# Four reorderings in a two-layer transformer megakernel: attention's last steps, the projection in gather-and-sum, the input stage's low parts, the scan's constants

**Profiler page.** One profiled execution on the slowest core, in us unless ns is written; L12 is line 12 of the kernel. 1 busy time (PEld: TensorE's weight loads), 2 busy tenths in 40 slices (PEclk: granted clock), 3 DMA queues, 4 the chain that ended last, 5 costly groups with the idle time before them and its releaser, 6 DMA issues. The chain is left out here.

```text
span 2973.0 us, 37174 instructions
## 1 busy us (share of the span) xinstructions
PE 2357.0 (79%) x11883; PEld 1549.7 (52%) x11883; DVE 2115.4 (71%) x2698; ACT 1201.5 (40%) x1946; POOL 1700.0 (57%) x945
## 2 busy tenths in 40 slices
PE   6985999995999999997666777338867776885886
PEld 5763444442878777874224565225525533552553
DVE  5576677772555555554656666679989999999998
ACT  2110434343444444542212555335534444453443
POOL 0005730002777777775760234378878877887886
PEclk9995999997999999998778988669978987997999
DMA  6726346534888787886892332589858876976772
GB/s 246 243 107 145 83 117 157 140 100 159 266 260 264 260 268 261 258 269 229 290 314 91 114 139 96 171 267 228 229 165 226 218 202 184 245 227 160 224 202 70
DMA packets 312098, 586.71 MB, mean 197 GB/s; under 512 B 32098, under 2 KB 131698, under 8 KB 307107
## 3 DMA queue, kind: packets, MB, share of 16 engines
q1 hardware_dynamic: 281442, 514.47, 57.2%
q0 software_dynamic: 24672, 67.27, 7.9%
q10 hardware_dynamic: 5856, 3.41, 0.5%
HBM read 458.70 MB, written 126.22 MB: 197 GB/s over the span
## 5 line engine op out<-in xcount | busy, mean ns | idle before, releaser
L2044 POOL TENSOR_TENSOR scan_inp<-in_lo,in_hi 128x2048 f32<-128x2048 f32 x128 | 583.7, 4561 | 168.3 <-DVE scan_kept L2156 157.5
L2022 ACT ACTIVATE scan_decay<-in_lo,scan_a 128x512 f32<-128x512 f32 x512 | 351.5, 688 | 250.3 <-DVE scan_state L2156 187.4
L2076 PE MATMUL scan_ug_ps<-scan_xc,scan_tern_ug 128*128 128x256 f32 x2048 | 303.8, 306 | 131.2 <-DVE scan_h L2177 131.2
L2076 PEld LDWEIGHTS scan_ug_ps<-scan_xc,scan_tern_ug 128*128 128x128 f32 x2048 | 279.1, 208 | 197.5 <-issue 196.3
L993 POOL TENSOR_TENSOR moe_gu_lo<-moe_gu_in,moe_gu_hi 128x2048 fp32r<-128x2048 f32 x64 | 295.3, 4613 | 80.7 <-ACT moe_gu_hi L1083 80.6
L753 ACT ACTIVATE att_probs<-att_st_ps 128x1024 f32<-128x1024 f32 (+1 forms) x192 | 154.8, 810 | 303.1 <-PE att_st_ps L677 208.0
L2168 DVE TENSOR_TENSOR scan_out<-scan_state,in_hi 128x512 f32<-128x512 f32 x384 | 257.5, 670 | 3.1 <-ACT top_w L2000 1.9
L2156 DVE TENSOR_TENSOR_SCAN scan_state<-scan_decay,top_w,scan_inp 128x512 f32<-128x512 f32 x192 | 241.6, 1280 | 8.9 <-ACT scan_decay L2022 6.0
L983 POOL COPY moe_index<-moe_tokens_of 128x2 uint32 (+1 forms) x64 | 71.8, 1122 | 305.8 <-DVE moe_tokens_of L1117 305.8
L780 DVE TENSOR_REDUCE att_top<-att_s_ps 128x1 f32<-128x512 f32 (+3 forms) x256 | 147.9, 589 | 121.5 <-PE att_s_ps L658 65.6
L2156 DVE TENSOR_TENSOR_SCAN scan_state<-scan_decay,scan_inp 128x512 f32<-128x512 f32 x192 | 229.8, 1219 | 5.9
(11 more groups left out here) (260 smaller groups left out, 5490.3 us busy)
## 6 DMA issues: line engine op xcount, KB each, us to landing
scan_tern_ug<-tern SPq DMA_DIRECT2D x128, 512.0 KB, 6.9
moe_gu_in<-in_w_gate SPq DMA_DIRECT2D x64, 512.0 KB
moe_gu_in<-in_w_up SPq DMA_DIRECT2D x64, 512.0 KB
moe_d_in<-in_w_down SPq DMA_DIRECT2D x64, 512.0 KB, 3.5
y_rows<-moe_y SPq DMA_DIRECT2D x64, 512.0 KB, 5.5
in_lo<-m_dt SPq DMA_DIRECT2D x128, 256.0 KB, 6.0
in_lo<-m_u SPq DMA_DIRECT2D x128, 256.0 KB, 9.1
scan_tern_down<-tern SPq DMA_DIRECT2D x128, 256.0 KB, 5.7
```

What stands on the lines that cost most here:

```text
L2022: nc.scalar.activation(decay[:, Q % 2], dtb[:, d % 2, j], ACT.Exp, scale=a_sb[:, CG * d + j, g:g + 1]).then_inc(decay_done, 1)
L2044: nc.gpsimd.tensor_tensor(inp[:, k % 2], ub[:, d % 2], bc[:, (n * SG + g) % BCS, 0, :].unsqueeze(1).broadcast_to([P, CG, CH]), ALU.mult).t ...
L2076: mm = nc.tensor.matmul(ug_ps[:, which], tern_ug[:, F % 4, which, P * k:P * (k + 1)], xc[:, part, k, SUB * sub:SUB * (sub + 1)], start=(k ...
```

**Old kernel.**

- Time, median of 3 runs: 2973.21 us (2971.43 to 2984.84)
- Profiled execution: its own time, its span: 2974.78 us, 2973.0 us
- Busy over the span: PE 79%, PEld 52%, DVE 71%, ACT 40%, POOL 57%
- Attention: last store issued, first load of the experts' stage issued: 707.73 us, 713.47 us
- Gather-and-sum: last gather issued, end of VectorE's work: 1551.54 us, 1591.05 us
- DMA share in 20 us slices of 1400 to 1560 us: 0.96, 0.76, 0.94, 1.01, 0.79, 1.01, 0.88, 0.93
- DMA share at 1560 to 1580 us: 0.18
- Input stage: VectorE's first and last work: 1597.86 us, 1927.67 us
- Input stage, 1660 to 1740 us: PE busy, DVE busy: 61.13 us, 52.74 us of 80 us
- Scan stage: first scan: 1951.90 us

**Task.**

```python
xn = layernorm(x)
x = x + attention(xn, Wqkv, bqkv, Wo, bo) + moe(xn, gate_w, w_gate, w_up, w_down)   # 16 heads; 64 experts, top 8
xn = layernorm(x)
x = x + mamba(xn, in_proj_w, conv_w, conv_b, x_proj_w, dt_proj_w, dt_proj_b, A, D, out_proj_w) \
      + ternary_ffn(xn, W_up, W_gate, W_down)
# mamba, with 1024 channels and 16 states:
x, gate = split(xn @ in_proj_w.T)
xt = silu(causal_conv4(x) + conv_b)
ts, B, C = split(xt @ x_proj_w.T)
dt = softplus(ts @ dt_proj_w.T + dt_proj_b)
state = state * exp(dt * A) + dt * B * xt      # along the tokens
y = (state @ C + xt * D) * silu(gate)
return y @ out_proj_w.T
```

**Change tried.** In attention, SyncE stores the rounded weights ahead of the turn's output, and the reciprocal is made in two halves, the first as soon as its sums are there. In gather-and-sum, the projection is two tiles ahead of the transposition, with four PSUM buffers in place of two, and the last chunk's parts are stored in two pieces. In the input stage, `low_ts` stands behind the first convolution; the first two `low_x` stand directly behind the convolutions, and the round trip, the mask and the finish of the second half stand between later ones; the last chunk's product u is made on VectorE in place of GpSimd. The scan's constants are loaded during the input stage into buffers that outlive it.

```diff
@@ attention: sync, visit
                     load_stacks(g + 1, b)
+                beside["store"](sp, g, b, turn)
                 sp.wait_ge(out_done, turn + 3)
                 sp.dma_start(attnT[bass.ds(g, 1), :, L * b:L * (b + 1)].rearrange("g p t -> (g p) t"),
                              out[:, b]).then_inc(stored[b], 16)
                 if g is not NG - 1:
                     load_v(g + 1, b)
-                beside["store"](sp, g, b, turn)
@@ attention: vector, visit
                 beside["ternary"](dve, g, b, turn)
+                dve.wait_ge(taken, turn * 4 + 4)
+                dve.wait_ge(out_done, turn + 2)
+                nc.vector.reciprocal(shares[:, 0:CH], sums[:, b, 0:CH]).then_inc(recip_done, 1)
                 dve.wait_ge(taken, turn * 4 + 6)
-                dve.wait_ge(out_done, turn + 2)
-                nc.vector.reciprocal(shares[:, :], sums[:, b, :]).then_inc(recip_done, 1)
-                dve.wait_ge(recip_done, turn + 1)
+                nc.vector.reciprocal(shares[:, CH:L], sums[:, b, CH:L]).then_inc(recip_done, 1)
+                dve.wait_ge(recip_done, turn * 2 + 2)
@@ gather-and-sum
+    OBUFS, AHEAD = 4, 2
-        o_ps = ctx.enter_context(nc.psum_tensor("comb_o_ps", [P, 2, D], F32))
+        o_ps = ctx.enter_context(nc.psum_tensor("comb_o_ps", [P, OBUFS, D], F32))
@@ gather-and-sum: sync, the last chunk
-            for part, done in ((HI, hi_done), (LO, lo_done)):
-                sp.wait_ge(done, NT)
-                sp.dma_start(xnT[part][NC - 1], f32(xT[part][:, :, :])).then_inc(parts_stored[part], 16)
+            for first, tiles in ((0, TPC - 1), (TPC - 1, 1)):
+                cols = bass.ds(first * P, tiles * P)
+                for part, done in ((HI, hi_done), (LO, lo_done)):
+                    sp.wait_ge(done, NT - TPC + first + tiles)
+                    sp.dma_start(xnT[part][NC - 1][:, :, cols], f32(xT[part][:, :, cols])).then_inc(parts_stored[part], 16)
@@ gather-and-sum: tensor
-                wait(pe, summed, (n - 2) * K + 1)
+                wait(pe, summed, (n - OBUFS) * K + 1)
...
-            project(0)
+            for n in range(AHEAD):
+                project(n)
             for n in range(NT):
-                if n + 1 < NT:
-                    project(n + 1)
+                if n + AHEAD < NT:
+                    project(n + AHEAD)
                 turn(n)
@@ input stage: sync
             def load_early():
                 dtb, ub, states = early
+                for dst, src in constants:
+                    sp.dma_start(dst, src).then_inc(early_loaded, 16)
                 sp.wait_ge(acc_ready, NC * MT)
...
-                        if n and m == 4:
+                        if n and m == 6:
                             store_softplus(n - 1, 1)
@@ input stage: gpsimd, end
-            for p in range(NPAIRS):
-                pool.wait_ge(dt_done, BEFORE_LAST + p + 1)
-                nc.gpsimd.tensor_tensor(fix_last[p], dt[:, pair(p)], xt[:, 1 - spare, pair(p)], ALU.mult).then_inc(u_done, 1)
@@ input stage: vector, softplus_last
+                    if p >= 3:
+                        dve.wait_ge(dt_done, BEFORE_LAST + p - 2)
+                        nc.vector.tensor_tensor(fix_last[p - 3], dt[:, pair(p - 3)], xt[:, 1 - spare, pair(p - 3)],
+                                                ALU.mult).then_inc(u_done, 1)
@@ input stage: vector, the loop over chunks
             for n in range(NC):
                 before = n > 0
-                if before:
-                    low_ts(n - 1)
                 for m in range(KI):
                     convolve(n, m)
+                    if before and m == 0:
+                        low_ts(n - 1)
...
-                        if m == 5:
+                        if m == 6:
                             finish(n - 1, 0)
-                if before:
-                    round_trip(n - 1, 1)
-                    mask(n - 1, 1)
                 for m in range(KI):
                     low_x(n, m)
+                    if before and m == 1:
+                        round_trip(n - 1, 1)
                     if before and m == 2:
+                        mask(n - 1, 1)
+                    if before and m == 4:
                         finish(n - 1, 1)
@@ scan
-        a_sb, d_sb = sb("a", [P, KI * CG, SG], F32), sb("d", [P, KI], F32)
-        ident = sb("ident", [P, P], F32)
+        a_sb, d_sb, ident = tables
...
-            act.dma_start(a_sb[:, :, :], A).then_inc(consts_loaded, 16)
-            act.dma_start(d_sb[:, :], Dp).then_inc(consts_loaded, 16)
-            act.dma_start(ident[:, :], consts["ident"]).then_inc(consts_loaded, 16)
             act.dma_start(out_w[:, :, :], out_wT.rearrange("(m p) d -> p m d", p=P)).then_inc(w_loaded, 16)
-            act.wait_ge(consts_loaded, 48)
...
-            dve.wait_ge(consts_loaded, 48)
```

More of the change, by code:

```diff
@@ L1220, in _ @@
                         sp.dma_start(xnT[part][c - 1], f32(turned_part(part, c - 1))).then_inc(parts_stored[part], 16)
-            for part, done in ((HI, hi_done), (LO, lo_done)):
-                sp.wait_ge(done, NT)
-                sp.dma_start(xnT[part][NC - 1], f32(xT[part][:, :, :])).then_inc(parts_stored[part], 16)
+            for first, tiles in ((0, TPC - 1), (TPC - 1, 1)):
[3 more added lines that the diff above has]
+                    sp.dma_start(xnT[part][NC - 1][:, :, cols], f32(xT[part][:, :, cols])).then_inc(parts_stored[part], 16)
             for b in range(2):
                 sp.wait_ge(stored[b], 16 * (NT // 2))
-                sp.wait_ge(parts_stored[b], 16 * NC)
+                sp.wait_ge(parts_stored[b], 16 * (NC + 1))
         @block.gpsimd
@@ L1267, in project @@
                 pe.wait_ge(in_loaded[n % BUFS], 32 * (n // BUFS + 1))
-                wait(pe, summed, (n - 2) * K + 1)
+                wait(pe, summed, (n - OBUFS) * K + 1)
                 for g in range(NG):
-                    nc.tensor.matmul(o_ps[:, n % 2, :], a_in[:, n % BUFS, g, :], w[:, g, :], start=(g == 0), stop=False)
-                nc.tensor.matmul(o_ps[:, n % 2, :], ones[:, :], bias[:, :], start=False, stop=False)
-                nc.tensor.matmul(o_ps[:, n % 2, :], ident[:, :], x_in[:, n % BUFS], start=False, stop=True).then_inc(o_ready, 1)
+                    nc.tensor.matmul(o_ps[:, n % OBUFS, :], a_in[:, n % BUFS, g, :], w[:, g, :], start=(g == 0), stop=False)
+                nc.tensor.matmul(o_ps[:, n % OBUFS, :], ones[:, :], bias[:, :], start=False, stop=False)
+                nc.tensor.matmul(o_ps[:, n % OBUFS, :], ident[:, :], x_in[:, n % BUFS], start=False, stop=True).then_inc(o_ready, 1)
             def turn(n):
@@ L1299, in add_row @@
                 nc.vector.scalar_tensor_tensor(total[:, b], yg[:, n % BUFS, k, :], top_w[:, n, k:k + 1],
-                                               o_ps[:, b, :] if k == 0 else total[:, b], ALU.mult, ALU.add).then_inc(summed, 1)
+                                               o_ps[:, n % OBUFS, :] if k == 0 else total[:, b], ALU.mult,
+                                               ALU.add).then_inc(summed, 1)
             def normalize(n):
@@ L1339, with mamba_in_phase @@
 TAPS = 4
-def mamba_in_phase(nc, consts, xnT, in_parts, conv_w, conv_b, x_wT, dt_wT, dt_b, xt_d, sg_d, dt_d, u_d, bc_d, small, first_xc, early):
+def mamba_in_phase(nc, consts, xnT, in_parts, conv_w, conv_b, x_wT, dt_wT, dt_b, xt_d, sg_d, dt_d, u_d, bc_d, small, first_xc, early, constants):
     with ExitStack() as ctx:
@@ L1484, in _ @@
             sp.wait_ge(bc_stored, 16 * NC)
-            sp.wait_ge(early_loaded, 16 * (2 * SPS + 2 * DS // SPS))
+            sp.wait_ge(early_loaded, 16 * (len(constants) + 2 * SPS + 2 * DS // SPS))
         @block.tensor
@@ L1760, in softplus_last @@
                         nc.vector.tensor_tensor(fix_last[p - 1], ex_last[p - 1], fix_last[p - 1], ALU.subtract).then_inc(last_lost, 1)
-                for p in range(NPAIRS + 2):
+                for p in range(NPAIRS + 3):
                     if p < NPAIRS:
@@ L1769, in softplus_last @@
                         nc.vector.tensor_tensor(fix_last[p - 1], lw_last[p - 1], fix_last[p - 1], ALU.add).then_inc(last_log, 1)
-                    if p >= 2:
+                    if 2 <= p <= NPAIRS + 1:
                         dve.wait_ge(last_log, p - 1)
@@ L1800, in _, with scan_ffn_phase @@
             softplus_last(NC - 1)
-def scan_ffn_phase(nc, consts, xnT, x1, tern_d, scales, A, Dp, out_wT, xt_d, sg_d, dt_d, u_d, bc_d, result, early, rest, carry):
+def scan_ffn_phase(nc, consts, xnT, x1, tern_d, scales, tables, out_wT, xt_d, sg_d, dt_d, u_d, bc_d, result, early, rest, carry):
     SG, CG = DS // SPS, P // CPS
@@ L1881, in scan_ffn_phase @@
         f_ps = ps("f_ps", [P, 2, D], F32)
-        consts_loaded, tables_done = sem("consts_loaded"), sem("tables_done")
+        tables_done = sem("tables_done")
         bc_loaded = [sem(f"bc_loaded{s}") for s in range(BCS)]
@@ L2243, in mega_layer_kernel @@
```

(8 more changed lines are left out.)

**Outcome.** Run time went down by 1.7%.

The changed kernel takes 2923.40 us (2919.53 to 2927.46, four runs) where the kernel before takes 2972.74 us; the ratio is 0.9828 with a 95% interval of 0.9805 to 0.9852, so 1.7% faster: clear of the noise, but below the 2% from which a change is called faster here. Its profiled execution took 2921.07 us with a span of 2919.3 us, 53.7 us under the span of before.

What follows compares the result with a forecast made beforehand. Each part was taken to act where an engine waits, mostly on the path that sets the end. Savings of 30, 14, 3, 8, 4 and 5 us sum to 64 us, less about 3 us for clocks: 2912 us, range 2896 to 2932.

Steps and rivals of the forecast that it cites:

- lower clocks: Whole kernel: lower granted clocks were to take back about 3 us of the 64 us saved.
- The input stage: Input stage: first low part at about 1703 us, not about 1711 us; 10 us a chunk, 30 us in all.
- the moved operations would fit between the later low parts: Input stage: condition for the 30 us, as VectorE idles there some 2.8 us of every 3.5.
- the way to a slower kernel: Input stage: round trip and mask, slowed beside GpSimd, delay low parts; 6 us more per chunk, about 2991 us; slower 0.015.
- The stage's end: Input stage's end: last product of u ends near 1932.6 us on VectorE, not 1936.8 us on GpSimd; 4 us.
- The scan's constants: Scan's start: the identity's load held the first VectorE operation until 1948.32 us; 5 us saved.
- Gather-and-sum: Gather-and-sum: 14 us from taking the projection out of the loop, 3 us from the smaller last store.
- The caution over the DMA queues: Gather-and-sum: DMA share already near 0.9 and some traffic moves there, so 14 us taken where 19 us seemed possible.
- Attention: Attention's end: half the 6.55 us reciprocal moves into idle time, weights' stores no longer behind the output; 8 us together.

**Why the prediction was right, and which of its terms were off.**

The prediction was 2912 us with a range of 2896 to 2932 us, from a sum of 64 us saved less 3 us for lower clocks. The changed kernel took 2923.40 us, inside the range and on the forecast side: 49.3 us were saved between the medians, not 61. Its chances were less good: it gave 0.95 to faster and 0.035 to the same, and by a limit of 2%, which lies at 2913 us, the result is the same. Most of its own range lay above that time, so 0.95 did not fit the range. The measured outcome has two main causes. The first low part of each chunk of the input stage no longer stands behind the softplus of the chunk before: with the low parts put back behind it the kernel took 2948.5 us. The projection in gather-and-sum no longer waits for the transposition of the tile before it: with that alone undone the kernel took 2938.9 us.

**The input stage, forecast 30 us, is the term that was too large.** The prediction said that the first `x_proj` of a chunk would come 10 us earlier. Counted from the low part of `ts`, it came 50.5 us into the chunk before and 40.5 us now, 10.1 us earlier, as forecast. Then it said that the moved operations would fit between the later low parts, as VectorE idled there some 2.8 us of every 3.5. That step failed, and the second half's finish is the operation that did not fit. The time was free on VectorE, but not beside GpSimd: the moved operations start GpSimd products of 2.4 to 3.1 us each, and a low part that meets one takes up to 2.9 us instead of 0.7 us. The changed kernel's timeline shows two low parts in 5.72 us while GpSimd works on two products:

```profile
1682.42 6.15 POOL L1676 TENSOR_TENSOR min_fix<-min_lw,min_fix 128x1024 f32<-128x1024 f32 x2 [1.76 <-DVE min_lw L1734]
1683.40 5.72 DVE L1722 TENSOR_TENSOR min_xt_lo<-min_xt,min_xt_hi 128x512 fp32r<-128x512 f32 x2
```

The kernel before had the sign already: the first three low parts of its second chunk took 6.20 us from 1710.23 us on, beside two such GpSimd products, and TensorE got the first one only at 1713.16 us:

```profile
1709.19 6.09 POOL L1667 TENSOR_TENSOR min_fix<-min_lw,min_fix 128x1024 f32<-128x1024 f32 x2
```

The view of the low parts' instructions (count, ns min/median/max) says it for the whole stage, the kernel before first, then the changed kernel:

```profile
L1716 DVE TENSOR_TENSOR min_xt_lo<-min_xt,min_xt_hi x32: 677/692/2855, 1635.0 to 1890.3; 128x512 fp32r<-128x512 f32 x32
```

```profile
L1722 DVE TENSOR_TENSOR min_xt_lo<-min_xt,min_xt_hi x32: 677/1924/2900, 1607.3 to 1838.3; 128x512 fp32r<-128x512 f32 x32
```

The median rose from 692 to 1924 ns, TensorE waited 12.6 us in place of 7.4 us for low parts, and three chunks gained 21.6 us. With the finish alone moved behind the last low part, the round trip and the mask staying between the others, the median was 693 ns, TensorE waited 7.3 us, and the chunks gained 28.9 us, nearly the 30:

```profile
L1722 DVE TENSOR_TENSOR min_xt_lo<-min_xt,min_xt_hi x32: 676/693/2897, 1602.8 to 1829.2; 128x512 fp32r<-128x512 f32 x32
```

The Trainium skill, page "SBUF — State Buffer", section "Who interferes with whom", states that a VectorE instruction with two inputs in SBUF contends with a GpSimd instruction that reads SBUF, and that whoever is first has the shared ports for the whole instruction while the other blocks fully. The traces agree: the low part has two such inputs, and its time lies between 0.7 us and the length of a GpSimd product, as if it waited for what is left of that product. So what the prediction named as the way to a slower kernel, low parts held up beside GpSimd, did happen, at a smaller price.

**The stage's end, forecast 4 us for u on VectorE, gave 1.7 us.** Counted from the start of the last softplus's VectorE work, VectorE ended the products of u 4.7 us earlier than GpSimd had, but the stage ended only 1.7 us earlier, 43.3 us from that start in place of 45.1 us. The rest was lost behind the stores: the last ones used to be spread over 16 us (1920.9 to 1936.8 us) and now go out within 11 us, and from the last issue to the next stage it took 4.8 us before and 7.7 us now. SyncE's program had also become nearly the limit. Eight early loads that held its queue 2.3 us each stand ahead of these stores; when the chunks were made 7.3 us shorter, by the finish moved behind the last low part, neither the stage nor the kernel (2922.9 us) followed until those loads went to GpSimd's queue, and with both the kernel took 2914.4 us. That this lies near the forecast of 2912 us does not support the forecast, since it holds two edits that the forecast had not.

**The scan's constants, forecast 5 us, gave 0.2 us up to the first scan: this step failed too.** The prediction read the wait for the identity's load (until 1948.32 us) as the last wait and left the eight products behind it at the 3.4 us that the trace showed. With the load gone they began with the barrier, together with GpSimd's two products of 4.5 us, and took 9.9 us; the first scan kept its place, 10.2 us behind the barrier. Before, the load had delayed them into the second half of GpSimd's work. When GpSimd's products waited for them they took 1.65 us, and the first scan came 6.6 us behind the barrier. In the kernel before and in the changed one the first scan starts 1.4 and 1.2 us behind the end of GpSimd's two products, so these two were what it waited for all along, through the eight that they held up (before first):

```profile
1941.58 8.95 POOL L2044 TENSOR_TENSOR scan_inp<-in_lo,in_hi 128x2048 f32<-128x2048 f32 x2 [4.82 <-POOLq L43]
```

```profile
1890.46 8.96 POOL L2049 TENSOR_TENSOR scan_inp<-in_lo,in_hi 128x2048 f32<-128x2048 f32 x2 [52.61 <-POOLq L43]
```

The stage as a whole took 1031.4 us before and 1028.9 us now (1028.5 to 1029.9 us in six executions of the new one); where it gained the rest was not found.

**Gather-and-sum, forecast 17 us, gave 18.4 us.** The mechanism held: first adds waited for a projection in a loop with normalize and transpose, although the rows were there. The two tiles ahead gave 14.0 us, as forecast; of the other 4.4 us the last store in two pieces gave 2.6 us, read from the end of VectorE's work to the next stage (6.8 us before, 4.2 us now). The caution over the DMA queues was right: the share stays at 0.79 to 1.00 until the last gathers, and VectorE now waits 41.8 us for rows.

**Attention, forecast 8 us, gave 8.4 us.** Half the reciprocal moved into idle time (3.2 us), and the weights' stores moved ahead of the output's (5.2 us, shown by putting them back: 8.87 us from the output's store to the experts' first load, and 3.69 us with the change). A further 2.5 us before that belong to no edit and may be the difference of two executions: six executions with the same attention reached the experts' first load at 701.1 to 705.5 us.

**Lower clocks, forecast to cost 3 us, do not show in the mean, but cost up to 3 us at the end of the input stage.** The mean granted clock was 0.9 over the span before and 0.91 after, and over the three chunks it rose with the shorter stops, from 0.87, 0.87 and 0.86 to 0.95, 0.93 and 0.90. But in the third chunk TensorE waited 3.44 us for a low part that GpSimd held up, the granted clock fell to 0.50 from 1835.7 us on, which is the lower of its two levels, 1.2 of 2.4 GHz, and stayed there for the last nine `x_proj` matmuls:

```profile
1835.77 0.66 PE L1522 MATMUL min_ssm_ps<-min_xt_lo,min_xw_hi 128*64 128x512 f32 x1 [3.44 <-DVE min_xt_lo L1722]
```

In the kernel before these nine ran at a granted clock of 1.00, 0.39 to 0.42 us each. Consecutive ones start 0.43 us apart at the lower level and 0.23 us apart at the upper one, so by an estimate from these rows the nine cost up to 1.8 us, part of why this chunk gained 5.5 us where the first gained 8.5 us. With the finish moved behind the last low part they took 0.39 to 0.41 us again. The 24 matmuls of the last dt ran at the lower level too (start and end of the stretch, us, busy time and count of PE, PEld, DVE, ACT and POOL, granted clock, DMA share, GB/s), before first:

```profile
1893.00:1941.00 48.00, 9.36 (x24) 6.30 (x24) 26.34 (x25) 16.44 (x19) 15.82 (x4) 0.53 0.61 195
```

```profile
1842.00:1890.00 48.00, 10.57 (x24) 7.37 (x24) 30.88 (x29) 16.80 (x19) 0.00 (x0) 0.50 0.66 210
```

With these matmuls slower at their start, the last softplus's VectorE work begins 4.4 us behind the last low part of `ts` in place of 3.2 us. With the low parts put back it was the same (10.57 us busy at a granted clock of 0.50), so their place did not lower the clock there; what did was not found. The first `x_proj` behind a stop still takes 0.66 us and later ones 0.39 us, so a stop of 7 us left the clock at its lower level as one of 18 us did. The Trainium skill, page "TensorE: Matmul & The Clock Gate", section "What's actually happening", describes this gate by its two levels, 1.2 and 2.4 GHz; the ratio of 0.43 to 0.23 us between starts agrees with a lower level of half speed.

**What to carry to other kernels.**

In these stages free time on VectorE beside a working GpSimd was not free: before moving an operation into it, look at what GpSimd runs there and at the longest time of the same operation, not its mean or median. When a wait is taken away, ask what stood ready behind it; here a load, a wait for low parts and a loop each hid a second limit close behind, and one experiment that removes the second one as well tells a wrong mechanism from a right one that was paid back. A DMA issue that takes 2 us of its queue's time lies on the path of all stores behind it.

**What the runs showed of the hardware.**

- Eight VectorE products of 128 x 128 took 1.65 us alone and 9.91 us when started together with two GpSimd products of 4.5 us. The view of these instructions in the changed kernel gives 273 ns as median and 4533 ns as longest: some of the eight last as long as a whole GpSimd product and the others run at full speed.

```profile
L2146 DVE TENSOR_SCALAR scan_dmat<-row_of,skip x8: 273/273/4533, 1890.8 to 1900.4; 128x128 f32<-128x128 f32 x8
```

- These products have one tensor and one column of scalars as inputs. The Trainium skill's "SBUF — State Buffer", section "Who interferes with whom", names `tensor_scalar` in its two-port modes among the operations that contend, which agrees with the 4533 ns.
- Eight loads of 256 KB, each row spread over 32 partitions, held SyncE's queue for 18.5 us, while the same eight were issued by GpSimd in 5.5 us. This is not a fixed price of the issue: single ones took 0.5 to 4.7 us in the changed kernel, and with the eight on GpSimd's queue the eight loads that SyncE still issued took 10.5 us in place of 5.2 us. The Trainium skill, page "DMA: Bandwidth & Descriptors", section "Rules for kernel authors", states that an outermost dimension below 16, here 4, confines a transfer to at most as many DMA engines. The traces agree for SyncE's queue: in the second half of these loads the DMA share was 0.26, about 4 of 16 engines, in the kernel before (1907 to 1917 us) and in the changed one (1858 to 1867 us). With them on GpSimd's queue it was 0.99 to 1.04 up to the last dt's first store. So that move changed how fast the loads went as well as where they queued, and no run separates the two.
